# Two graph layers on one core: the last x1 on VectorE, and seven squares of column 14 summed with column 15

## The edit

The three squares beside steps 249 to 251 go to the tail too. Of column 14's fifteen squares, the eight of even rows are held alone; the seven of odd rows are summed in PSUM together with the same row's square of column 15, and one add on VectorE serves both. The tail has then 24 sums of 31 squares, where it had 28 of 28. The last block's x1 is computed on VectorE between the first adds of the held squares, in three parts; its two powers stay on GpSimd. Blocks 0 to 14 are as before.

```diff
@@ -27,8 +27,6 @@
 
 FOLD_AT, SAVE_AT, RELEASE, TURN_AT, LIN_AT = 1, 2, 8, 9, 11
 
-HELD = 12
-
 GROUPS = [(i,) for i in range(NB)]
 
 
@@ -53,19 +51,28 @@
 
     beside = [[] for _ in range(STEPS + 1)]
     rest = []
-    for c in range(NB - 1):
+    for c in range(NB - 2):
         count = c + 1
         for i in range(count):
             s = NB * (c + 1) + RELEASE + (i * NB + NB - 1) // count
-            (beside[s] if s < STEPS and (c < NB - 2 or i < count - HELD) else rest).append((i, c))
-    return beside, rest + [(i, NB - 1) for i in range(NB)]
-
-
-BESIDE, TAIL = second_reads()
-
-AGAIN = [sq for some in BESIDE for sq in some] + TAIL
+            (beside[s] if s < STEPS else rest).append((i, c))
+    return beside, rest
+
+
+BESIDE, _REST = second_reads()
+
+
+HELD = [[sq] for sq in _REST] + [[(i, NB - 2)] for i in range(0, NB - 1, 2)]
+ROW_SUMS = [[(i, NB - 2), (i, NB - 1)] if i % 2 and i < NB - 1 else [(i, NB - 1)] for i in range(NB)]
+
+AGAIN = [sq for some in BESIDE for sq in some] + [sq for some in HELD + ROW_SUMS for sq in some]
 AGAIN_BEFORE = [sum(len(some) for some in BESIDE[:s]) for s in range(STEPS + 2)]
-FIRST_TAIL = len(AGAIN) - len(TAIL)
+FIRST_TAIL = AGAIN_BEFORE[STEPS + 1]
+
+SUMS = [[n] for n in range(FIRST_TAIL)]
+for _some in HELD + ROW_SUMS:
+    _n = SUMS[-1][-1] + 1
+    SUMS.append(list(range(_n, _n + len(_some))))
 
 LOADS = []
 for _s in range(STEPS):
@@ -74,8 +81,8 @@
 LOADS += [("again", n) for n in range(FIRST_TAIL, len(AGAIN))]
 PLACE = {use: n for n, use in enumerate(LOADS)}
 LAST_ADD = {}
-for _n, (_i, _c) in enumerate(AGAIN):
-    LAST_ADD[_i] = _n
+for _n, _some in enumerate(SUMS):
+    LAST_ADD[AGAIN[_some[0]][0]] = _n
 
 
 def two_layers(nc, adj_sq, x_nat, x_t, w_t, wqk_t, w1_rows, scalars, out):
@@ -121,7 +128,7 @@
             sup_t_ready fold_ready sup_saved nb_saved x1_ready ones_set first_zeroed
             xt_turned xt_ready self_added u_ready u_saved
             z_ready zz_ready r_part r_ready rn_ready y_ready ve_ready rstd_ready out_ready
-            out_stored tail_chain""".split()
+            last_norm last_norm_root last_spread last_spread_root out_stored tail_chain""".split()
         m = {n: sem(n) for n in names}
         scores_ready = [sem(f"scores_ready{t}") for t in range(T)]
         att_ready = [sem(f"att_ready{t}") for t in range(T)]
@@ -363,17 +370,18 @@
                 mm.then_inc(m["neigh_done"], 1)
 
             def again(n):
-                i, j = AGAIN[n]
-                at = PLACE["again", n]
-                pe.wait_ge(m["x1_ready"], j + 1)
-                pe.wait_ge(slot_landed[slot(at)], landed(at))
-                if n >= 1:
-                    pe.wait_ge(m["again_added"], added_before(n))
-                for t in range(T):
-                    o = D * (t % 2)
-                    mm = pe.matmul(again_acc(n)[o:o + D, :], with_one(j * T + t), ring[:, slot(at), t, :],
-                                   start=t < 2, stop=t >= 2)
-                mm.then_inc(m["again_done"], 1)
+                for at in SUMS[n]:
+                    i, j = AGAIN[at]
+                    place = PLACE["again", at]
+                    pe.wait_ge(m["x1_ready"], j + 1)
+                    pe.wait_ge(slot_landed[slot(place)], landed(place))
+                    if n >= 1 and at == SUMS[n][0]:
+                        pe.wait_ge(m["again_added"], added_before(n))
+                    for t in range(T):
+                        o = D * (t % 2)
+                        mm = pe.matmul(again_acc(n)[o:o + D, :], with_one(j * T + t), ring[:, slot(place), t, :],
+                                       start=at == SUMS[n][0] and t < 2, stop=at == SUMS[n][-1] and t >= 2)
+                    mm.then_inc(m["again_done"], 1)
 
             def fold_support(i):
                 pe.wait_ge(m["sup_t_ready"], i + 1)
@@ -467,7 +475,7 @@
             support(STEPS - 1)
             neighbours(STEPS - 1)
 
-            last = len(AGAIN) - NB
+            last = len(SUMS) - NB
             again(FIRST_TAIL)
             fold_support(NB - 1)
             for n in range(FIRST_TAIL + 1, last):
@@ -718,12 +726,12 @@
                 dve.tensor_tensor(qk32[j % 2][:, :, :, 0], tqk[j % 2], c2s, ALU.mult).then_inc(m["qk_ready"], 1)
 
             def add_again(n):
-                i = AGAIN[n][0]
+                i = AGAIN[SUMS[n][0]][0]
                 if n == 0:
                     dve.wait_ge(m["first_zeroed"], 1)
                 if i >= 1:
                     dve.wait_ge(m["nb_saved"], i)
-                dve.wait_ge(m["again_done"], n + 1)
+                dve.wait_ge(m["again_done"], SUMS[n][-1] + 1)
                 dve.tensor_tensor(nb_t[:, i, :], again_acc(n)[:, :], nb_t[:, i, :], ALU.add)\
                     .then_inc(m["again_added"], 1)
 
@@ -736,6 +744,38 @@
                     own = nb_t[o, i, :].rearrange("p (k b c) -> p k b c", b=2, c=P)[:, :, b, :]
                     ins = dve.tensor_tensor(own, own, x1_t[o, :, :], ALU.add)
                 ins.then_inc(m["self_added"], 1)
+
+            def last_norm():
+
+                dve.wait_ge(m["sup_saved"], NB)
+                dve.wait_ge(m["x1_ready"], NB - 1)
+                then(dve.tensor_tensor(wa[:, :, :], sup_n[:, :, :], sup_n[:, :, :], ALU.mult))
+                then(dve.tensor_reduce(rc[:, 6, :], wa[:, :, :], AX.X, ALU.add))
+                then(dve.scalar_tensor_tensor(out=rc[:, 5, :], in0=wa[:, :, 0], scalar=-2.0, in1=rc[:, 6, :],
+                                              op0=ALU.mult, op1=ALU.add))
+                then(dve.scalar_tensor_tensor(out=rc[:, 6, :], in0=rc[:, 5, :], scalar=-1.0, in1=rc[:, 5, :],
+                                              op0=ALU.mult, op1=ALU.max))
+                dve.tensor_scalar(rc[:, 6, :], rc[:, 6, :], 1e-8, None, ALU.max).then_inc(m["last_norm"], 1)
+
+            def last_spread():
+
+                dve.wait_ge(m["last_norm_root"], 1)
+                then(dve.tensor_tensor(wa[:, :, :], sup_n[:, :, :], spread(rc[:, 5, :]), ALU.mult))
+                dve.wait_ge(m["x_row_landed"], 16 * (NB - 2))
+                then(dve.tensor_tensor(wa[:, :, :], wa[:, :, :],
+                                       x_in[:, (NB - 1) % 2, :].rearrange("p (t d) -> p t d", d=D), ALU.add))
+                then(dve.tensor_reduce(rc[:, 0, :], wa[:, :, :], AX.X, ALU.add))
+                then(dve.tensor_scalar(rc[:, 1, :], rc[:, 0, :], 1.0 / D, None, ALU.mult))
+                then(dve.tensor_tensor(wc[:, :, :], wa[:, :, :], spread(rc[:, 1, :]), ALU.subtract))
+                then(dve.tensor_tensor(wb[:, :, :], wc[:, :, :], wc[:, :, :], ALU.mult))
+                then(dve.tensor_reduce(rc[:, 2, :], wb[:, :, :], AX.X, ALU.add))
+                dve.tensor_scalar(rc[:, 3, :], rc[:, 2, :], 1.0 / D, EPS, ALU.mult, ALU.add)\
+                    .then_inc(m["last_spread"], 1)
+
+            def last_x1():
+                dve.wait_ge(m["last_spread_root"], 1)
+                dve.tensor_tensor(x1_of(NB - 1), wc[:, :, :], spread(rc[:, 4, :]), ALU.mult)\
+                    .then_inc(m["x1_ready"], 1)
 
             def swap_queries(i):
                 o = slice(i * S, (i + 1) * S)
@@ -811,8 +851,15 @@
                     swap_queries(i + 2)
             for n in range(AGAIN_BEFORE[STEPS - 1], AGAIN_BEFORE[STEPS]):
                 add_again(n)
-            last = len(AGAIN) - NB
-            for n in range(FIRST_TAIL, last):
+            last = len(SUMS) - NB
+            last_norm()
+            add_again(FIRST_TAIL)
+            add_again(FIRST_TAIL + 1)
+            last_spread()
+            add_again(FIRST_TAIL + 2)
+            add_again(FIRST_TAIL + 3)
+            last_x1()
+            for n in range(FIRST_TAIL + 4, last):
                 add_again(n)
             add_again(last)
             add_self(NB - 1)
@@ -957,8 +1004,12 @@
             pool.wait_ge(m["rest_loaded"], 16 * 3)
             pool.tensor_tensor(w_lin[:, :], w_rows[:, 0, :], w_rows[:, 1, :], ALU.subtract)
             pool.drain()
-            for i in range(NB):
+            for i in range(NB - 1):
                 finish_x1(i)
+            pool.wait_ge(m["last_norm"], 1)
+            pool.tensor_tensor(rc[:, 5, :], rc[:, 6, :], half[:, 0:T], ALU.pow).then_inc(m["last_norm_root"], 1)
+            pool.wait_ge(m["last_spread"], 1)
+            pool.tensor_tensor(rc[:, 4, :], rc[:, 3, :], half[:, 0:T], ALU.pow).then_inc(m["last_spread_root"], 1)
             for g in range(len(GROUPS) + 2):
                 if g >= 2:
                     root(g - 2)
```

## The program it belongs to

```python
def layer0(x, adj, W, b, scale, Wq, bq, scale_q, Wk, bk, scale_k, att_bias, att_scale):
    h = lorentz_linear(x, W, b, scale)
    q = lorentz_linear(h, Wq, bq, scale_q)
    k = lorentz_linear(h, Wk, bk, scale_k)
    qm = concatenate([-q[:, :1], q[:, 1:]], axis=-1)
    att = adj * sigmoid((2.0 + 2.0 * (qm @ k.T)) / att_scale + att_bias)
    support = att @ h
    inner = -support[:, :1] ** 2 + sum(support[:, 1:] ** 2)
    return support / sqrt(clip(abs(-inner), 1e-08, None))

def layer1(X, adj, W, b):
    deg = clip(sum(adj, axis=1) + 1.0, 1.0, None)
    h_neigh = (adj @ X + X) / deg
    out = relu(concatenate([X, h_neigh], axis=1) @ W + b)
    return out / maximum(norm(out), 1e-12)

x1 = layernorm(x + layer0(x, adj, ...))
x2 = layernorm(x1 + layer1(x1, adj, ...))
```

## The kernel as it stood

| what | value |
|---|---|
| time, median of 3 runs | 1508.72 us (1507.1 to 1510.07) |
| the profiled execution: its time | 1505.33 us |
| the profiled execution: its span | 1503.5 us |
| PE (TensorE matmul) busy | 1452.8 us, 97% |
| DVE (VectorE) busy | 888.2 us, 59% |
| ACT (ScalarE) busy | 844.9 us, 56% |
| POOL (GpSimd) busy | 307.1 us, 20% |
| chain that ended last | PE 87%, issue 6%, DVE 4%, POOL 2%, ACT 1% |

### Its profile

One profiled execution on the slowest core, in us unless ns is written; L12 is line 12 of the kernel. 1 busy time (PEld: TensorE's weight loads), 2 busy tenths in 40 slices (PEclk: granted clock), 3 DMA queues, 4 the chain that ended last, 5 costly groups with the idle time before them and its releaser, 6 DMA issues.

```text
span 1503.5 us, 23859 instructions
## 1 busy us (share of the span) xinstructions
PE 1452.8 (97%) x9056; PEld 620.5 (41%) x9056; DVE 888.2 (59%) x1640; ACT 844.9 (56%) x1538; POOL 307.1 (20%) x680
## 2 busy tenths in 40 slices
PE   7897999999999999999999999999999999999994
PEld 6553444444444434344433434333333333333342
DVE  5777777666665656565564646445555454444377
ACT  3767777766665656565554545444444443444267
POOL 4433303213030303030110303003020030030357
PEclk9979999999999999999999999999999999999997
DMA  9434788779786968686876878677777777877881
GB/s 316 147 112 168 256 296 323 264 272 336 258 336 234 360 250 341 255 330 258 318 285 263 329 287 344 239 294 311 284 309 279 289 311 281 311 290 288 328 357 43
DMA packets 61848, 419.16 MB, mean 279 GB/s; under 512 B 7074, under 2 KB 11363, under 8 KB 11493
## 3 DMA queue, kind: packets, MB, share of 16 engines
q1 hardware_dynamic: 61734, 417.64, 73.1%
HBM read 415.52 MB, written 2.10 MB: 278 GB/s over the span
## 4 chain that ended last, share of the span: by engine, by line
PE 87%; issue 6%; DVE 4%; POOL 2%; ACT 1%; DMA 0%; POOLq 0%; SPq 0%; DVEq 0%; ACTq 0%
PE bank L349 28%; PE bank L295 14%; PE bank L374 14%; PE bank L298 14%; PE bank L361 14%; PE bank L383 1%; POOL one_and_x L914 1%; DVE h L755 1%; PE bank L397 1%; POOL degree L901 1%; DVE neighbour_t L727 0%; POOL relu_sums L907 0%; PE bank L391 0%; DVE q_row_swapped L764 0%; DVE x_of_row L765 0%
## 5 line engine op out<-in xcount | busy, mean ns | idle before, releaser
L538 ACT ACTIVATE bank<-bank,score_constants 128x512 f32<-128x512 f32 x1024 | 707.9, 749 | 564.3 <-PE bank L298 563.8
L644 DVE TENSOR_TENSOR product<-bank,adjacency_ring 128x512 f32<-128x512 f32 x1024 | 664.4, 689 | 292.4 <-ACT bank L538 291.6
L349 PE MATMUL bank<-product,h 128*64 128x512 f32 x2048 | 484.4, 594 | 0.0
L295 PE MATMUL bank<-q_stack,k_stack 128*64 128x512 f16 x2048 | 395.4, 382 | 8.0 <-DVE product L644 8.0
L298 PE MATMUL bank<-q_row_swapped,k_stack 128*64 128x512 f16 x2048 | 393.9, 381 | 0.0
L727 DVE TENSOR_TENSOR neighbour_t<-bank,neighbour_t 128x512 f32<-128x512 f32 x136 | 94.0, 691 | 283.5 <-PE bank L374 283.5
L374 PE MATMUL bank<-adjacency_ring,one_and_x 128*64 128x512 f32 x1088 | 255.1, 593 | 0.0
L361 PE MATMUL bank<-adjacency_ring,one_and_x 128*64 128x512 f32 x960 | 225.9, 592 | 0.0
L349 PEld LDWEIGHTS bank<-product,h 128*64 128x64 f32 x2048 | 144.6, 138 | 195.2 <-issue 150.3
L858 POOL TENSOR_TENSOR work_a<-support_nat 128x256 f32<-128x256 f32 x16 | 9.8, 614 | 1006.9 <-ACT support_nat L497 1006.9
L295 PEld LDWEIGHTS bank<-q_stack,k_stack 128*64 128x64 f16 x2048 | 116.5, 110 | 162.1 <-issue 65.1
(11 more groups left out here) (115 smaller groups left out, 668.0 us busy)
## 6 DMA issues: line engine op xcount, KB each, us to landing
adjacency_ring<-adj_sq SPq DMA_DIRECT2D x392, 1024.0 KB, 6.9
x_of_row<-x_nat SPq DMA_DIRECT2D x16, 128.0 KB, 4.5
x<-product SPq DMA_DIRECT2D x16, 128.0 KB, 1.7
neighbour_t<-x_t SPq DMA_DIRECT2D x1, 1560.0 KB
neighbour_t<-x_t SPq DMA_DIRECT2D x2, 260.0 KB
w_rows_sb<-w_rows SPq DMA_DIRECT2D x1, 193.0 KB, 12.9
w_folded<-wqk_t SPq DMA_DIRECT2D x1, 32.5 KB
w_folded<-w_t SPq DMA_DIRECT2D x1, 16.2 KB
```

The source lines that it names most:

```text
L295: pe.matmul(to[o:o + D, :], kst[:, c + o:c + o + D], q1[:, i * S:(i + 1) * S], start=True, stop=False)
L349: mm = pe.matmul(acc_sup[o:o + D, :], h[:, j * T + t, :], prod[s % 2][:, t, :], start=k == 0 and t < 2, stop=k == NB - 1 and t >= 2)
L538: act.activation(of[:, :], of[:, :], ACT.Sigmoid, bias=cst[:, 6:7], scale=cst[:, 5:6]).then_inc(att_ready[t], 1)
L644: dve.tensor_tensor(prod[s % 2][:, t, :], score_bank(s, t)[:, :], ring[:, slot(n), t, :], ALU.mult)\
```

## Forecast, written ahead of the run

TensorE was taken as the limit at the end of the last row block, VectorE as pacing the row sums; 12.0 - 0.5 - 3.4 - 2.2 = 5.9 us gained gives 1502.8 us, range 1500.3 to 1505.8.

## Timing with the edit

About level: a run takes 0.43% less time than it did.

The changed kernel takes 1499.96 us (median of 7 runs, 1498.25 to 1502.83). The kernel before took 1507.1 us in the runs beside it (median of 7, 1505.31 to 1510.07). The ratio is 0.9957, with a 95% interval of 0.9941 to 0.9972: 6.5 us of 1507.1 us, between 4.2 and 8.9 us. The two profiled spans differ by 1503.5 - 1496.8 = 6.7 us.

A forecast was written before the change was run, and what follows sets the result against it.

The forecast's parts named there:

- First step: Ahead of the turn of the last x1: x1 takes an estimated 8 us on VectorE, the turn comes about 11.5 us earlier.
- adds that come late: While VectorE works on the last x1 it adds no sums; three banks cover that almost fully, 0.5 us allowed.
- Second step: Row sums behind the turn: doubled rows 1 and 3 cost 3.4 us unhidden, the five others 0.44 us each, 2.2 us.
- Third step: Row sums behind the turn: a doubled and a single row take TensorE 7.56 us, against VectorE's 7.12 us.
- smaller miss: Row sums: VectorE and TensorE don't overlap across unequal rows, 4.64 + 3.56 a pair, leaving about 2 us of gain.
- The sum: Whole tail: 12.0 - 0.5 - 3.4 - 2.2 = 5.9 us gained, with what follows the last row unchanged.
- The strongest way to a slower end: Tail transfers at the steps' 265 GB/s, 3.96 us a square: squares land only at 1488.7 us, kernel about 1512.5 us; slower 0.05.

## Looking back

### Why the prediction came out as it did

**The main cause.** The time fell from 1507.1 to 1499.96 us (ratio 0.9957, 0.9941 to 0.9972) because seven squares of column 14, 7 x 1.72 = 12.0 us of TensorE work, no longer stand ahead of the turn of the last x1, and because among the rows behind it they cost only half of that, 5.89 us: there TensorE waited 0.58 us a row for VectorE, and a square summed in PSUM with that of its row needs no add on VectorE. The tail, from the last neighbour sum to the end with the three squares that stood beside the steps counted in, takes 99.47 us before and 93.45 us after.

**The short x1 and the moved squares gain only together; how much, depends on the shared sums and on the banks.**

| what runs | tail, us, with the squares beside the steps | ratio to before (95% interval) |
|---|---|---|
| before | 99.47 | 1 |
| only the last x1 on VectorE | 99.62 | 0.9999 (0.9987 to 1.001) |
| only the squares moved, x1 on GpSimd | 101.45 | 1.0009 (0.9993 to 1.0024) |
| both, but each moved square with an add of its own | 98.31 | 0.9988 (0.9973 to 1.0003) |
| the same, with four banks for the row sums in place of three | 95.87 | 0.9977 (0.996 to 0.9995) |
| the changed kernel | 93.45 | 0.9957 (0.9941 to 0.9972) |

The last x1 took 17.2 us on GpSimd, and the held squares existed to cover it. On VectorE it takes 7.26 us. With eleven held squares behind the fold (the product from which x1 starts) that is worth nothing, since TensorE is busy for 19 us all the same. With seven squares and x1 on GpSimd, TensorE stands idle for 5.59 us ahead of the turn, and the 2.3 us of slower work behind the wait are lost as well. Only together do they let the turn come 11.9 us earlier.

**First step: the turn comes about 11.5 us earlier, with x1 ready in an estimated 8 us.** It held. x1 took 7.26 us with four adds in between, and the turn came 5.15 + 6.76 = 11.91 us earlier: three squares beside the steps, and 15.03 us in place of 21.79 us from the last neighbour sum to the turn. The forecast allowed 0.5 us for adds that come late while VectorE works on x1. In the timelines the seven held squares behind the fold took 12.35 us, and 12.24 us with x1 left on GpSimd, where no add is late: 0.1 us.

**Second step: doubled rows, which take two squares, cost their full 1.72 us while the pipeline fills, 0.44 us later.** The mechanism held, the split was off. The forecast put two rows into the filling, 3.4 us, and five behind it, 2.2 us. The traces show +4.21 us from the turn to the scaling of row 3, VectorE's first operation on the row's linear product, and +1.68 us from there to row 14. The linear product of row 3 comes behind the square of row 5, so three doubled rows lie ahead of it: 5.15 us, less the 0.94 us by which VectorE was late there before and is no longer: its scaling began at 1448.07 us with the product done at 1447.1 us, and now follows the product at 0.03 us. The four others cost 0.42 us each. The two misses nearly cancel: 5.89 us in place of 5.6 us. That the first ones are hidden by nothing was shown by holding the squares of rows 1 and 3 as well: the turn came 3.45 us later and the tail stayed at 93.56 us.

**Third step: TensorE, and not VectorE, sets the pace of the pairs of a doubled and a single row, at 7.56 us.** It held: a pair takes 7.52 us and VectorE now waits 0.33 us in it. The smaller miss that the forecast named, rows that do not overlap and take 4.64 + 3.56 = 8.20 us a pair, did not come. By the forecast's own terms it would have left 12.0 - 0.5 - 3.4 - 5 x 1.08 = 2.7 us, and not about 2 us. What the forecast did not see is how much hangs on the shared sum in PSUM. With an add of its own for each of the seven squares the pair took 8.52 us and most of the gain went: the tail was 98.31 us. The loss has two halves. VectorE's second add with its wait takes 0.83 us more, where VectorE had 0.33 us to spare. And three sums a pair through three banks make TensorE wait 0.93 us for an add. With a fourth bank the pair fell to 7.92 us and the tail to 95.87 us, so each half is 2.4 us, and 3.6 of the 6.02 us stay without any shared sum. That three banks and own adds lose about what seven adds of 0.69 us take, 4.8 us, is a coincidence of the two halves.

**The sum: 5.9 us forecast, 6.02 us in the traces.** That they agree so closely is partly luck: the turn came 0.4 us earlier than forecast, and the rows cost 0.3 us more. What follows row 14 lasts 16.34 us in both, as the forecast assumed. The predicted time, 1502.8 us, was counted down from 1508.72 us. The same kernel had a median of 1507.1 us in the runs beside the changed one, and 1499.96 us lies 0.3 us below the stated range. Taken by the ratio, 1508.72 x 0.9957 = 1502.2 us.

**The strongest way to a slower end, transfers at 265 GB/s, did not come.** The transfers follow the slots that come free: 211 GB/s in the last steps, 374 in the held run, 424 in the first rows, where the transfer engines were busy all the time. TensorE waited for no square. The 265 GB/s was what the steps asked for, and no limit: the kernel before already moved 419 GB/s from 1431 to 1441 us. The Trainium skill's page "DMA: Bandwidth & Descriptors", section "Where 436 GB/s comes from", gives 435.2 GB/s as the ceiling of the ports into SBUF; the 424 GB/s here agree with it. The same section says that between HBM and SBUF the HBM side, about 358 GB/s, is the limit; the squares come from HBM, and on this one core the measured 424 GB/s decides against that.

**Why x1 is so much shorter on VectorE.** For the last x1 a 128x256 multiply took 0.61 us on GpSimd and 0.43 us on VectorE. The larger part is the sums over 64 elements: GpSimd halves the row in six adds, from 1408.05 to 1410.42 us in the run with the squares moved and x1 left there, 2.37 us; VectorE has one reduction of 0.42 us. There are three such sums in the chain. The Trainium skill's page "GPSIMD Engine Reference", section "Engine selection", advises VectorE for both, and says that GpSimd is about two times slower for two-input operations; the trace has 1.4 times at this size.

### What to carry to other kernels

Work that covers a latency is not free: if the latency can be shortened, the cover can be moved to where its engine waits, but only both together pay, so each tried alone looked worthless here. Before moving work among stages, count for each the bottleneck's spare time per round and how many rounds really have it; rounds in which a pipeline still fills have none. When more products per round go through the same accumulators, sum them in place if they end in the same result: it spares the add and the bank, and here each was half of the 4.86 us that sums of their own cost.

### What the runs showed of the hardware

With the squares moved and x1 left on GpSimd, TensorE came back from 5.59 us without work at the lower of its two levels, 1.2 GHz. The granted clock was 1.00 until 1422 us, within the wait, and 0.50 from 1423 to 1428 us; from 1429.4 us, after the work behind the wait had run at the lower level, it was 1.00 again. A square took 3.63 us where it takes 1.92 us at full clock, and 2.3 us went on top of the wait. The Trainium skill's page "TensorE: Matmul & The Clock Gate", section "What's actually happening", names 1.2 and 2.4 GHz as the two levels and activity as what lifts the clock; the granted clocks of 0.50 and 1.00 here agree with it.

With an add of its own for each moved square, two adds on VectorE that follow each other through the same sum took 1.51 us together. One takes 0.68 us, and two that do not depend on each other took 1.28 us in the changed kernel: 0.23 us for the wait of the second on the first.
